# Three streams reordered in the layer pipeline: VectorE's first nine sums, GpSimd's ten products, and one wait of TensorE

**Trace summary.** The page is one execution under the profiler, slowest core; times in us unless marked ns, Lnnn a source line. Parts: engine busy times, 40 slices in busy tenths (PEclk is TensorE's granted clock), DMA queues, the critical chain, the costliest instruction groups (busy, mean ns, idle before and its releaser), DMA issues. The chain is left out here.

```text
span 2769.5 us, 29472 instructions
## 1 busy us (share of the span) xinstructions
PE 2365.1 (85%) x9260; PEld 1688.8 (61%) x9261; DVE 1683.4 (61%) x2667; ACT 1170.7 (42%) x2005; POOL 1404.3 (51%) x1023
## 2 busy tenths in 40 slices
PE   4568989989989998998998998868998997199997
PEld 3245656656656666656665665767776776066665
DVE  3787787777777777777778778353776442122222
ACT  4455565555555555555555553221001331033332
POOL 2866766765776765775766776150222221511111
PEclk9779999999999999999999999966999997599999
DMA  5211211221211221111121111040001000631110
GB/s 168 65 50 39 69 44 53 69 69 46 69 39 58 69 69 46 54 53 50 54 61 38 38 46 38 0 119 0 1 1 61 1 1 31 226 110 47 49 44 26
DMA packets 106414, 150.42 MB, mean 54 GB/s; under 512 B 30076, under 2 KB 64048, under 8 KB 105520
## 3 DMA queue, kind: packets, MB, share of 16 engines
q1 hardware_dynamic: 99632, 127.80, 15.4%
q0 software_dynamic: 6656, 21.05, 2.1%
HBM read 83.46 MB, written 26.62 MB: 40 GB/s over the span
## 5 line engine op out<-in xcount | busy, mean ns | idle before, releaser
L745 DVE TENSOR_TENSOR double<-double,tu 128x1024 f32<-128x1024 f32 x320 | 393.4, 1229 | 212.1 <-POOL tu L577 197.9
L341 PE MATMUL bank<-xt,at_w 128*128 128x512 f32 x768 | 385.7, 635 | 78.8 <-DVE cosv L671 72.6
L418 PE MATMUL bank<-mp_w,hid 128*128 128x256 f32 x2048 | 452.4, 379 | 0.0
L418 PEld LDWEIGHTS bank<-mp_w,hid 128*128 128x128 f32 x2048 | 388.9, 190 | 53.5
L466 ACT ACTIVATE cosv<-bank,bt 128x512 f32<-128x512 f32 x192 | 131.2, 683 | 472.6 <-PE bank L341 451.9
L341 PEld LDWEIGHTS bank<-xt,at_w 128*128 128x128 f32 x768 | 142.9, 199 | 284.1 <-DVE cosv L671 157.6
L568 POOL TENSOR_SCALAR var_eps<-mv 128x4 f32<-128x4 f32 x72 | 17.2, 239 | 486.7 <-DVE mv L661 484.0
L529 ACT ACTIVATE hid<-bank,fcb 128x512 f32<-128x512 f32 x256 | 176.3, 690 | 146.6 <-PE bank L401 145.5
L399 PE MATMUL bank<-xt_hi,fc_hi 128*128 128x512 f32 x512 | 215.8, 421 | 18.8 <-DVE cosv L671 16.1
L401 PE MATMUL bank<-xt_hi,fc_lo 128*128 128x512 f32 x512 | 201.1, 393 | 0.0
L400 PE MATMUL bank<-xt_lo,fc_hi 128*128 128x512 f32 x512 | 200.9, 392 | 0.0
(11 more groups left out here) (223 smaller groups left out, 5234.8 us busy)
## 6 DMA issues: line engine op xcount, KB each, us to landing
rol<-ring SPq DMA_DIRECT2D x96, 448.0 KB, 3.4
filt<-c_filter SPq DMA_DIRECT2D x32, 512.0 KB, 4.0
order<-c_fill SPq DMA_DIRECT2D x40, 258.0 KB, 3.1
arena<-L_ffn_W SPq DMA_DIRECT2D x8, 1024.0 KB, 6.2
arena<-L_ffn_W POOLq DMA_DIRECT2D x8, 1024.0 KB, 7.7
rol<-ring SPq DMA_DIRECT2D x192, 32.0 KB, 3.0
rows<-order SPq DMA_DIRECT2D x40, 130.0 KB, 2.1
rows<-order SPq DMA_DIRECT2D x40, 128.0 KB, 2.2
```

The costliest lines, as they stand in the source:

```text
L341: mm = pe.matmul(C[i % 2], at_w[:, k, j, P * e:P * e + P], xt1[:, k, :], start=(k == 0), stop=(k == EH - 1))
L418: mm = pe.matmul(D[b][:, t * E:(t + 1) * E], hid[:, f, at:at + P], mp_w[:, f, :], start=False, stop=(t == 1 and f == FC - 1))
L745: V.tensor_tensor(o, i0, i1, f).then_inc(s["ham_step"], 1)
```

**Old kernel.**

| what | value |
|---|---|
| time, median of 3 | 2767.3 us (2767.22 to 2776.55) |
| profiled execution: its time, its span | 2771.24 us, 2769.5 us |
| TensorE busy over the span | 2365.1 us (85%) |
| VectorE, GpSimd, ScalarE busy over the span | 1683.4, 1404.3, 1170.7 us |
| one step, 966.17 to 1017.91 us | 51.74 us: TensorE busy 46.76, VectorE 39.32, GpSimd 36.92, ScalarE 29.08 |
| granted TensorE clock, 240 to 700, 700 to 1200, 1200 to 1700 us | 0.99, 0.99, 0.99 |
| the same, 1800 to 2769 us | 0.87 |
| ScalarE in that step, at 991.32 us | table load 1.28 us ahead of the first GELU (0.69 us) |

**Task.**

```python
def _to_quaternion(x):
    return jnp.stack([x, jnp.diff(x, axis=1, prepend=x[:, :1]), jnp.roll(x, 1, axis=2), jnp.cos(x)], axis=-1)

def _attention(x, aw, ab, pw, pb):
    qkv = (x @ aw + ab).reshape(B, S, H, 3 * HD)
    q, k, v = jnp.split(qkv, 3, axis=-1)
    qk = _hamilton(_to_quaternion(q), _to_quaternion(k))
    qkv_p = _hamilton(qk, _to_quaternion(v))
    f = jnp.fft.fftn(qkv_p.astype(jnp.complex64), axes=(-3, -2))
    out = jnp.fft.ifftn(f * _spectral_filter(S), axes=(-3, -2)).real
    a = out[..., 0] * (1.0 + 0.1 * _modulation(S))
    return a.reshape(B, S, E) @ pw + pb

def _layer(x, p):
    x = x + _attention(_layernorm(x, ln1w, ln1b), aw, ab, pw, pb)
    h = _layernorm(x, ln2w, ln2b)
    return x + jax.nn.gelu(h @ fw + fb, approximate=False) @ mw + mb
```

**Modification.** VectorE: among operations 2 to 9, the fractions 2 to 5 and the filter multiply each move to an earlier place. GpSimd: the ten products now run in a row, and the scales of the second norm (`rstd(n - 2, 2)`) and of the next layer's first norm (`rstd(n + 2, 1)`) come after them. TensorE: `mp(n, 0)` now waits for the last GELU only ahead of the first matmul that reads its result, and starts after the one before it.

```diff
             def mp(n, b):
...
                 if b == 0:
-                    after(pe, s["gelu"], FC * (g + 1))
+                    after(pe, s["gelu"], FC * g + FC - 1)
...
                     for f in range(FC):
+                        if b == 0 and t == 0 and f == FC - 1:
+                            after(pe, s["gelu"], FC * (g + 1))
...
                     product(g, 5, b[3], c[1])
-                if on(n - 2):
-                    rstd(n - 2, 2)
                 if 1 <= n + 1 < L:
...
                 if on(n - 1):
                     product(g, 6, b[1], c[3])
                     product(g, 7, b[1], c[2])
-                if on(n + 2):
-                    rstd(n + 2, 1)
                 if on(n - 1):
                     product(g, 8, b[2], c[1])
                     product(g, 9, b[3], c[0])
+                if on(n - 2):
+                    rstd(n - 2, 2)
+                if on(n + 2):
+                    rstd(n + 2, 1)
...
                 op(2, acc, acc, None, plus, 0)
+                frac(n, 2)
                 op(3, acc, acc, None, minus, 1)
+                frac(n, 3)
                 op(4, tot, acc, tp[:, :, 1:CW + 1], plus)
-                frac(n, 2)
+                filtered(n - 2)
                 op(5, acc, acc, None, plus, 2)
                 op(6, tot, tot, qs, mul)
-                frac(n, 3)
                 op(7, acc, acc, tm[:, :, :], plus)
+                frac(n, 4)
                 op(8, acc, acc, None, plus, 3)
-                filtered(n - 2)
                 op(9, tm[:, :, :], acc, q0, mul)
+                frac(n, 5)
                 if on(g):
                     dve.wait_ge(s["roll_in2"], 48 * n)
                 op(10, acc, k0, v2, mul)
-                frac(n, 4)
                 op(11, tot, tot, tm[:, :, :], minus)
                 op(12, acc, acc, None, plus, 4)
-                frac(n, 5)
                 op(13, acc, acc, None, plus, 5)
```

**Effect.** Change in run time: -2.9%.

The kernel after takes 2688.5 us (2686.6 to 2691.0) against 2767.3 us before: ratio 0.9706, 95% interval 0.9687 to 0.9724, or 79 us less. The profiled execution took 2688.84 us, its span was 2687.1 us.

A forecast was written before the change was run, and what follows sets the result against it. TensorE's own list was taken to bound the kernel; filter multiply 51.8, fractions 28 and GELU 23.3 sum to 103 us, less some 3 at the fold steps: 2767.3 - 100 = 2667 us, between 2650 and 2695.

The forecast's parts named there:

- TensorE's own list bounds the kernel: In the step of 51.74 us TensorE is busy for 46.76 us, VectorE for 39.32, so TensorE's idle time counts.
- The products in a row remove a wait of 4.37 us of VectorE that is off the path: GpSimd's reorder removes VectorE's 4.37 us wait, off the path, but lets VectorE keep up with steps of some 48 us.
- The filter multiply (51.8 us): Over the layers, issuing the filter multiply earlier on VectorE returns the 51.8 us that TensorE waited for it.
- the fractions (28 us): Earlier fractions on VectorE return about 28 of the 44.8 us TensorE waited for them ahead of query/key/value matmuls.
- The GELU wait, 23.3 us: Seven TensorE matmuls now run while the last GELU ends, which returns 23.3 us.
- The 15.6 us of `fc`: TensorE's wait in `fc` for fractions stays: its third block waits about as long for the GELU after a 1.28 us table load.
- The scales of the second norm come too late (the way to the other side): Norm scales behind product 9 delay norm and `t2`, costing 5 us in 29 steps: about 2811 us; chance of slower 0.03.

**Why the prediction was right in its range and 21 us off in its middle.**

The forecast was 2667 us, between 2650 and 2695; the kernel takes 2688.5 us, so 79 us came where 100 were expected. That it came this near is partly luck, as errors cancel.

The main cause of the gain is that two bounds of almost the same length were lowered together. A usual step, from one start of `r` to the next, took 51.35 us before and 48.62 after (50.22 where the clock fell), and the 24 usual steps carry 47 of the 82 us between the two profiled executions. A closed loop of VectorE and GpSimd took 51.33 us: operation 1 to the end of the moments 23.18, GpSimd's scales, last products, differences and next products 26.98, and operation 1 ending 1.08 us behind the product then running. TensorE's list with its waits took 51.07 us, as the kernel with GpSimd's part alone shows. The parts, added one after another, gave by their ratios to the kernel before: GpSimd's reorder 30 us (ratio 0.9892), TensorE's later wait another 30 us (0.9782), VectorE's reorder the last 21 us (0.9706); that is 81 us in sum, against 79 by the medians. In another order the shares would be others: TensorE's later wait alone was worth 6 us.

- **"TensorE's own list bounds the kernel."** Wrong as put. It was one of two bounds. With TensorE's later wait alone, the wait for the GELU (23.3 us) went, and the kernel took 2765.9 us, ratio 0.9979. Its waits for fractions grew from 43.8 to 71.4 us (240 to 1660 us).
- **The products in a row remove a wait of 4.37 us of VectorE that is off the path.** The wait went, but off the path it was not. Alone, GpSimd's reorder took 30 us off: 9 us in the usual steps, 11 us in the three later steps that fold weights, 6 us ahead of them, where the first layer's weights are folded. With it put back in the kernel after, the time rose to 2719.4 us.
- **The filter multiply (51.8 us) and the fractions (28 us) come back.** Their waits did go (51.8 to 2.9 us, and 44.8 to 12.8), but this is the step that failed by size: on top of the other two parts VectorE's reorder was worth 21 us, not 80. TensorE ran ahead into the next thing that VectorE does late. The transposes `t1` need the PSUM banks that the two residual additions free, and these stayed behind operation 13; the wait of 2.0 us in 27 steps, 54.0 us, is new and was in no term of the sum. Behind it the granted clock fell in about every second step (0.62 over 4.5 us where another step has 1.00), about 18 us in the usual steps.
- **Are this wait and the clock behind it the missing 21 us and more?** Yes: with the additions one operation earlier the wait was 0.7 us, the clock stayed at 1.00 in the usual steps, and the time was 2656.4 us; four operations earlier the wait was gone and the time was 2652.1 us. The second is only 4 us better: a loop of VectorE and GpSimd of 48.10 us then stands against a step of 48.11, read from the trace and not tested by a run.
- **The GELU wait, 23.3 us.** Right in mechanism and nearly in size, 30 us, but only once GpSimd's order had been changed.
- **The 15.6 us of `fc` are not gained.** Right: 15.4 us stayed, 8.2 of them now for the GELU behind the table load.
- **The scales of the second norm come too late (the way to the other side).** This did not happen. ScalarE's norms did come to wait for their scales (27.5 us in all, 1.1 before), but TensorE has no wait for ScalarE's normed rows among those of 240 to 1790 us.

How the size came out near: between the third and the last `r` the profiled execution took 1503.0 us before and 1430.1 after, 73 us less; the rest of the 82 us lies ahead of it and behind. In these 73 us TensorE's waits of over 0.15 us are 55 us less: of those named above 104 us went and 54 came new, and the smaller ones make up the rest. Its shorter gaps are 4 us less. Its busy time is 15 us less although the clock falls added 18, and the sum had neither of the two. A part of this shorter busy time can be explained: when the 0.78 us wait for the GELU went on top of GpSimd's reorder, the usual step fell by 1.06 us, as the first matmul behind a wait takes 0.50 us instead of 0.39, and starts behind the end of the one ahead of it, where in a row one starts every 0.23 us. The rest is left open. The 30 us of GpSimd's reorder, which the sum had put at nothing, are no further amount but lie within these: without it the other two parts leave the kernel at 2719.4 us. So what the sum left out on one side (the new wait and the clock) was in part made good by what it left out on the other.

**What to carry to other kernels.**

A sum of the waits of the busiest engine is not yet a forecast of the gain, as each term holds only if the wait behind it doesn't grow: list, for every wait that goes, the next instruction of that engine which waits for the same other engine, and ask when that one will be ready. Look for closed loops between engines that return in each step, and add up their length: where one is as long as the step, shortening anything outside of it gives next to nothing, and a part of a change can be worth 6 us alone and 30 beside another part, as TensorE's was here. An off-path wait of 4 us may be a sign of such a loop, not of slack.

**What the runs showed of the hardware.**

A VectorE operation with both inputs in SBUF does not run beside a GpSimd product that reads SBUF. Operation 1 of a group (`double<-tm,tp`) took 1.22 us when no product was running, and 1.52, 1.63, 2.41, 2.76 and 3.12 us in different kernels and steps, and each time it ended 1.08 to 1.10 us behind the end of the product that had started ahead of it. The sums whose first input lies in PSUM kept their 1.23 us beside the same products. The Trainium skill, "SBUF — State Buffer", section "SBUF: two separate sides", says that the port pair which VectorE and GpSimd share is held for a whole instruction by whichever starts first, and that a VectorE operation with two SBUF inputs needs it against a GpSimd operation that reads SBUF. By that rule the loser waits for the whole product, and these traces agree.

The granted clock of TensorE fell behind a wait of 2.0 us in the middle of a step, in 11 of 24 usual steps, and cost 1.6 us each time; with waits of 1.44 us in the same place (GpSimd's order put back) and of 0.7 us (the additions one operation earlier) the usual steps kept 1.00. With the additions four operations earlier this wait was gone, and the only usual steps with a fall were the two beside another wait of 2.00 us, for a fraction. Why the clock fell behind every second such wait and not behind each one is left open.
